# Seven block products for all four token chunks of the gate and up products, with a new order of the additions on VectorE

## What was changed

- `SUMS` becomes `(True, True)`: the unit of chunks 2 and 3 also makes its blocks from seven products. `unit` itself keeps its order.
- The sums of tokens for chunks 2 and 3 are new. GpSimd makes chunk 2's part first (`second_sums`, once chunk 2 is there), then the rest once chunk 3 is there (`more_token_sums`, in pieces of 256 columns). The difference of chunk 3's halves replaces them in place (`other_sum`): two of four by VectorE and two by GpSimd, after the half tile's matmuls have read chunk 3. The sums lie where the high and low parts of `Wqkv` were, and these move to other buffers.
- VectorE: in each unit the additions of bank copies (`gate_0`, `up_1`, `gate_1`) are put ahead of quantisation work or at other places among it, and the next tile's weight sums follow each other. ScalarE's copies move in the same way.
- The weights of the half tile and of tiles 1 and 2 are also loaded early (`early_half`, `early_tiles`) and their maxima taken in the attention of batch 0 (`early_half_max`, `early_tile_max`). The flags of tiles 0 and 1 are made by two transposes on TensorE and a maximum on VectorE (`low_rows`, `low_flags`) instead of by GpSimd.
- The first `down` takes its tiles in another order, the ones kept in SBUF first. VectorE's loop over batches, and tiles 2 and 3 on TensorE, are unrolled.

```diff
+            def held(i, k):
+                return tx[:, 1, i, :, k, :].bitcast(F32).rearrange("p a (e s) -> p e a s", e=2)
+            def second_sums(k):
+                for i, half in ((2, 0), (1, 1)):
+                    hi, lo = (xn[:, 2, part, half * HK + k, :].rearrange("p (e a s) -> p e a s", e=2, a=2)
+                              for part in range(2))
+                    nc.gpsimd.tensor_tensor(held(i, k), hi, lo, ALU.add).then_inc(t_step, 1)
+            def more_token_sums(k):
+                for e in range(2):
+                    base = MADE_FIRST + 22 * k + 11 * e
...
+                    w0, w1 = t1_work[:, 0, :], t1_work[:, 1, :]
+                    nc.gpsimd.tensor_tensor(w1, x(0, k), x(1, k), ALU.add).then_inc(t_step, 1)
+                    nc.gpsimd.tensor_tensor(w0, x(0, HK + k), x(1, HK + k), ALU.add).then_inc(t_step, 1)
+                    pool.wait_ge(t_step, base + 1)
+                    nc.gpsimd.tensor_tensor(split(w1), split(w1), held(2, k)[:, e], ALU.subtract).then_inc(t_step, 1)
+                    pool.wait_ge(t_step, base + 3)
+                    nc.gpsimd.tensor_tensor(w0, w0, w1, ALU.subtract).then_inc(t_step, 1)
+                    nc.gpsimd.tensor_copy(t(0, 0), w1).then_inc(t_step, 1)
+                    pool.wait_ge(t_step, base + 5)
+                    nc.gpsimd.tensor_tensor(t(0, 1), w1, t(0, 0), ALU.subtract).then_inc(t_step, 1)
+                    pool.wait_ge(t_step, base + 6)
+                    nc.gpsimd.tensor_tensor(split(w1), held(1, k)[:, e], split(w0), ALU.subtract).then_inc(t_step, 1)
+                    pool.wait_ge(t_step, base + 7)
+                    nc.gpsimd.tensor_copy(t(2, 0), w1).then_inc(t_step, 1)
+                    nc.gpsimd.tensor_copy(t(1, 0), w0).then_inc(t_step, 1)
+                    pool.wait_ge(t_step, base + 9)
+                    nc.gpsimd.tensor_tensor(t(2, 1), w1, t(2, 0), ALU.subtract).then_inc(t_step, 1)
+                    nc.gpsimd.tensor_tensor(t(1, 1), w0, t(1, 0), ALU.subtract).then_inc(t_step, 1)
+            def other_sum(i, k):
+                w = t3_pool_work
+                nc.gpsimd.tensor_tensor(w, xn[:, 3, 0, k, :], xn[:, 3, 0, HK + k, :], ALU.subtract).then_inc(t3_pool_step, 1)
+                pool.wait_ge(t3_pool_step, 5 * i + 1)
+                nc.gpsimd.tensor_tensor(w, w, xn[:, 3, 1, k, :], ALU.add).then_inc(t3_pool_step, 1)
+                pool.wait_ge(t3_pool_step, 5 * i + 2)
+                nc.gpsimd.tensor_tensor(w, w, xn[:, 3, 1, HK + k, :], ALU.subtract).then_inc(t3_pool_step, 1)
+                pool.wait_ge(t3_pool_step, 5 * i + 3)
+                nc.gpsimd.tensor_copy(xn[:, 3, 0, k, :], w).then_inc(t3_pool_step, 1)
+                pool.wait_ge(t3_pool_step, 5 * i + 4)
+                nc.gpsimd.tensor_tensor(xn[:, 3, 1, k, :], w, xn[:, 3, 0, k, :], ALU.subtract).then_inc(t3_pool_step, 1)
+                pool.wait_ge(t3_pool_step, 5 * i + 5)
+            for i in range(3):
+                early_max(i)
             pool.wait_ge(xhi_ok, 2 * TT)
             pool.wait_ge(xlo_ok, 2 * TT)
             for k in range(HK):
                 token_sums(k)
-            for n in range(IT + HT):
+            pool.wait_ge(xhi_ok, 3 * TT)
+            pool.wait_ge(xlo_ok, 3 * TT)
+            for k in range(HK):
+                second_sums(k)
+            pool.wait_ge(xhi_ok, B * TT)
+            pool.wait_ge(xlo_ok, B * TT)
+            pool.wait_ge(t_step, MADE_FIRST)
+            for k in range(HK):
+                more_token_sums(k)
+            pool.wait_ge(gu_ready, B)
+            for i, k in enumerate(range(T3_DVE, HK)):
+                other_sum(i, k)
+            low_parts(2, 0)
+            for n in range(3, IT + HT):
                 reduce_max(n + QKV, 1 - n % 2)
                 low_parts(n, n % 2)
...
-            SUMS = (True, False)
+            SUMS = (True, True)
+            def low_rows(n, par, bank):
+                pe.wait_ge(lo_sum_ok, 2 * n + 2)
+                for g in range(2):
+                    mm = nc.tensor.transpose(ps[0:1, bank, g * P:(g + 1) * P], lo_sum[:, par, g:g + 1], ident[:, :])
+                mm.then_inc(lo_row_ready, 1)
...
+            def other_sums_made():
+                pe.wait_ge(t3_step, 5 * T3_DVE)
+                pe.wait_ge(t3_pool_step, 5 * (HK - T3_DVE))
...
-            ORDERS = [[NI - 1, NI] + list(range(4, 12)), [1, 2, 3] + list(range(12, 16)), list(range(16, 20))]
-            ALL_TILES = ORDERS[0] + ORDERS[1] + ORDERS[2]
+            BACK_ORDER = [list(range(4, 8)), list(range(8, 12)), [1, 2, 3], list(range(12, 16)), list(range(16, 20))]
+            ALL_TILES = [NI - 1, NI] + [n for group in BACK_ORDER for n in group]
...
+            def early_half_max():
+                dve.wait_ge(early_in_ok, 48)
+                nc.vector.tensor_reduce(early_wmax[:, 0, :], early_half.rearrange("p (g n) -> p g n", g=2), AX_X,
...
                 exponent_biases(b)
+                if isinstance(b, int) and b == 0:
+                    early_tile_max(1)
+                if not more:
+                    gu_scales(0, 0)
                 soft_normalise(b)
                 if more:
                     normalise(b + 2)
                 else:
-                    gu_max(0, 0, half=True)
-                    gu_scales(0, 0)
                     half_errors()
                 qk_low(b + 1)
                 prob_t_low(b)
-            with dve.Fori(0, B - 2) as b:
+                if not more:
+                    low_flags(0, 0, 0)
+            for b in range(B - 2):
                 batch(b)
                 copy_v(b + 1)
                 attn_low(b)
                 v_low(b + 1)
             batch(B - 2, more=False)
-            gu_max(1, 1)
-            copy_v(B - 1, range(0, TT // 2))
             gu_scales(1, 1)
-            copy_v(B - 1, range(TT // 2, TT))
+            copy_v(B - 1)
             off_grid(1, 1)
             for i in (0, 2, 1, 3):
                 weight_sum(1, 1, i)
-            for g in range(2):
-                gu_error(1, 1, g)
             attn_low(B - 2)
             v_low(B - 1)
             row_maxima(B - 1, range(TT))
             exponent_biases(B - 1)
+            for g in range(2):
+                gu_error(1, 1, g)
             soft_normalise(B - 1)
```

The order of the additions on VectorE and of the copies on ScalarE:

```diff
                 nc.vector.tensor_tensor(sig0[r, buf, :], sig0[r, buf, :], mag[r, buf, :],
                                         ALU.mult).then_inc(inter_ok, 1)
-                quantise(j, buf, act_q[r, HALF_SLOT, c * CH:(c + 1) * CH], r)
                 if c == 0:
                     prob_t_low(B - 1)
+                if c == B - 1:
+                    gate_0(1, 0, 1)
+                quantise(j, buf, act_q[r, HALF_SLOT, c * CH:(c + 1) * CH], r)
                 if c == 2:
                     attn_low(B - 1)
+                    low_flags(1, 1, 1)
             dve.wait_ge(attn_lo_ok, B * DT)
+            def other_sum(k):
+                w = t3_work
+                if k > 0:
+                    dve.wait_ge(t3_step, 5 * k)
+                nc.vector.tensor_tensor(w, xn[:, 3, 0, k, :], xn[:, 3, 0, HK + k, :], ALU.subtract).then_inc(t3_step, 1)
+                dve.wait_ge(t3_step, 5 * k + 1)
...
+                nc.vector.tensor_copy(xn[:, 3, 0, k, :], w).then_inc(t3_step, 1)
+                dve.wait_ge(t3_step, 5 * k + 4)
+                nc.vector.tensor_tensor(xn[:, 3, 1, k, :], w, xn[:, 3, 0, k, :], ALU.subtract).then_inc(t3_step, 1)
             def first_half(n, par, before, prepare):
-                if before is not None:
-                    gate_1(*before)
-                gate_0(n, 0, par)
-                if before is not None:
+                if before is None:
+                    dve.wait_ge(t_step, MADE_FIRST + 22 * T3_DVE)
+                    dve.wait_ge(gu_ready, B)
+                    other_sum(0)
+                else:
+                    gate_0(n, 0, par)
                     up_1(*before)
                     inter_1(*before)
-                if prepare:
-                    gu_max(n + 1, 1 - par)
-                else:
-                    dn_max(0, 0, 16, first=True)
-                if before is not None:
                     quantise_1(*before)
+                    if prepare:
+                        gu_max(n + 1, 1 - par)
+                    else:
+                        dn_max(0, 0, 16, first=True)
                     inter_0(*before)
+                gate_1(n, 0, par)
                 if prepare:
                     gu_scales(n + 1, 1 - par)
                 else:
                     dn_scales(0, 0)
                 if before is not None:
                     quantise_0(*before)
+                else:
+                    other_sum(1)
             def second_half(n, par, prepare):
-                gate_1(n, 0, par)
+                gate_0(n, 1, par)
                 if prepare:
                     off_grid(n + 1, 1 - par)
                     weight_sum(n + 1, 1 - par, 0)
-                    weight_sum(n + 1, 1 - par, 2)
```

(104 more changed lines are left out.)

132 lines of the change are left out of this document (85 added, 47 removed).

## The computation

```python
xn = layernorm(x)                                   # x: (4, 512, 1024), no gain or bias
# attention: one head of 256, Wqkv (1024, 768), Wo (256, 1024)
q, k, v = split(xn @ Wqkv + bqkv, 3)
attn = softmax(q @ k.T / sqrt(256)) @ v @ Wo + bo
# feed-forward: w_gate, w_up (2752, 1024), w_down (1024, 2752), all of them -s, 0 or s
gate, up = (xn / 128) @ w_gate.T, (xn / 128) @ w_up.T
q = trunc(clip(silu(gate) * up * 128, -128, 127))   # int8
down = trunc(clip((q @ w_down.T) * 128, -128, 127)) # int8
out = x + attn + down
```

## The kernel as it stood

| | before |
|---|---|
| median of 3 runs | 973.52 us (973.15 to 976.22) |
| the profiled execution's own time | 973.28 us |
| its span in the trace | 971.5 us |
| TensorE (PE) busy | 951.8 us, 98% |
| VectorE (DVE) busy | 771.8 us, 79% |
| ScalarE (ACT) busy | 580.6 us, 60% |
| GpSimd (POOL) busy | 99.5 us, 10% |
| granted TensorE clock, mean | 0.998 |

### Its profile

One profiled execution on the slowest core, in us unless ns is written; L12 is line 12 of the kernel. 1 busy time (PEld: TensorE's weight loads), 2 busy tenths in 40 slices (PEclk: granted clock), 3 DMA queues, 4 the chain that ended last, 5 costly groups with the idle time before them and its releaser, 6 DMA issues.

```text
span 971.5 us, 14047 instructions
## 1 busy us (share of the span) xinstructions
PE 951.8 (98%) x4696; PEld 458.8 (47%) x4696; DVE 771.8 (79%) x1445; ACT 580.6 (60%) x852; POOL 99.5 (10%) x132
## 2 busy tenths in 40 slices
PE   6999999999999999999999999999999999999997
PEld 5556565644444444444444444444444444444443
DVE  7878776567888888888888888888888678888885
ACT  4543435586666666677666666666666655555552
POOL 0049960000000000000000000000000000000000
PEclk9999999999999999999999999999999999999999
DMA  7120200120111111111111111111114584444421
GB/s 263 49 87 1 87 0 23 44 87 2 66 66 65 65 43 65 65 65 65 65 60 34 57 65 65 65 65 65 65 43 152 232 352 153 164 152 151 151 97 45
DMA packets 18307, 85.08 MB, mean 88 GB/s; under 512 B 2272, under 2 KB 3552, under 8 KB 12512
## 3 DMA queue, kind: packets, MB, share of 16 engines
q1 hardware_dynamic: 18272, 84.62, 24.0%
HBM read 65.21 MB, written 18.35 MB: 86 GB/s over the span
## 4 chain that ended last, share of the span: by engine, by line
PE 81%; DVE 10%; ACT 5%; issue 2%; DMA 1%; DVEq 0%; SPq 0%; ACTq 0%
PE ps L674 43%; PE ps L855 15%; PE ps L816 4%; PE ps L511 2%; PE ps L559 2%; PE ps L513 2%; PE ps L515 2%; PE ps L538 2%; DVE gu_in L1008 2%; ACT gu_w L1504 2%; PE ps L524 1%; PE ps L528 1%; PE ps L526 1%; DVE work L1201 1%; ACT work L1582 1%
## 5 line engine op out<-in xcount | busy, mean ns | idle before, releaser
L674 PE MATMUL ps<-xn,gu_w 128*128 128x512 f16 x1680 | 378.4, 379 | 2.1 <-DVE work L1213 1.6
L674 PEld LDWEIGHTS ps<-xn,gu_w 128*128 128x128 f16 x1680 | 162.8, 98 | 203.8 <-DVE work L1213 10.5
L1582 ACT ACTIVATE work<-work 128x512 f32<-128x512 f32 (+1 forms) x88 | 55.4, 629 | 121.8 <-DVE work L1231 98.9
L1201 DVE SCALAR_TENSOR_TENSOR work<-work 128x512 f16<-128x512 f32 (+1 forms) x120 | 83.1, 692 | 4.1
L674 PE MATMUL ps<-xn,gu_s 128*128 128x512 f16 x336 | 79.4, 379 | 0.0
L674 PE MATMUL ps<-tx,gu_s 128*128 128x512 f16 x336 | 76.1, 379 | 0.4 <-DVE work L1208 0.4
L1194 DVE TENSOR_SCALAR work<-work 128x512 f32<-128x512 f32 (+1 forms) x120 | 50.6, 422 | 26.7 <-ACT work L1582 25.7
L855 PE MATMUL ps<-xn,tx 128*128 128x512 f16 x256 | 60.5, 379 | 0.0
L855 PE MATMUL ps<-xn,gu_in 128*128 128x512 f16 x256 | 60.5, 379 | 0.0
L1509 ACT ACTIVATE gu_w<-gu_in,to_unit_n 128x1024 f16<-128x1024 f32 x42 | 48.2, 1148 | 17.1 <-DVE gu_in L1008 17.1
L1197 DVE TENSOR_SCALAR work<-work 128x512 f32<-128x512 f32 (+1 forms) x120 | 51.9, 433 | 4.1
(11 more groups left out here) (185 smaller groups left out, 1645.5 us busy)
## 6 DMA issues: line engine op xcount, KB each, us to landing
gu_in<-w_gu SPq DMA_DIRECT2D x21, 1024.0 KB, 4.8
down_in<-w_down SPq DMA_DIRECT2D x7, 1408.0 KB, 7.4
spill<-act_q SPq DMA_DIRECT2D x19, 512.0 KB, 2.6
xn<-spill SPq DMA_DIRECT2D x4, 2048.0 KB, 10.7
tx<-x_feat SPq DMA_DIRECT2D x8, 1024.0 KB, 5.7
gu_in<-x_tok SPq DMA_DIRECT2D x8, 512.0 KB, 4.0
gu_w<-x_tok SPq DMA_DIRECT2D x8, 512.0 KB, 6.3
out<-tx SPq DMA_DIRECT2D x16, 256.0 KB, 3.1
```

The lines of the kernel that those rows point to most:

```text
L674: mm = nc.tensor.matmul(ps[:, bank, :], w[k], x[k][part], start=(start and k == 0 and part == 0), stop=(k == HK - 1 and part == 1), skip_g ...
L1201: nc.vector.scalar_tensor_tensor(sgn[r, buf, :], tmp[r], ONES_DOWN, sgn[r, buf, :], ALU.subtract, ALU.mult).then_inc(signed_ok, 1)
L1582: nc.scalar.activation(mag[r, buf, :], src, ACT.Abs, scale=scale).then_inc(mag_ok, 1)
```

## Timing with the edit

Change in run time: -2.9%.

The changed kernel took 945.48 us (945.15 to 946.49, 4 runs) against 973.46 us (973.15 to 976.22, 4 runs): ratio 0.9708, 95% interval 0.9696 to 0.972, so 28.0 us less. The profiled execution took 945.15 us with a span of 943.4 us. A second set of runs on another chip gave 945.88 against 973.9 us, ratio 0.9703 (0.9686 to 0.972).

A forecast was written before the change was run, and what follows sets the result against it. TensorE was taken to set the time in the tiles. From 973.5 us, 36.3 came off for the dropped product and 5 was added for VectorE beside GpSimd, giving 942.2; predicted 942 us, range 935 to 953.

The forecast's parts named there:

- The dropped product: In each of 21 tiles, eight matmuls of 0.216 us fewer: 1.73 us a tile, 36.3 us in all, tile at 24.19 us.
- The order keeps TensorE fed: In the tiles, VectorE's 21.47 us fill 89%; each bank addition arrives about 1 us ahead of the matmuls needing it.
- strongest way to slower: In the tiles, VectorE's order becomes a chain: 26.1 us a tile instead of 24.19, 983 us; slower overall given 0.05.
- VectorE beside GpSimd: Last softmax, half tile's quantisation, weight sums and tile 1: VectorE's SBUF operations slow while GpSimd adds, 5 us lost.
- the last softmax: Before the tiles, four normalisations beside GpSimd at 0.6 us extra each: 2.4 us on its path.
- GpSimd done near 215 us: Before the tiles, GpSimd's chunk 2 and 3 sums take some 55 us from about 157 us; needed near 235 us.
- About a microsecond either way: In front of the tiles, early weight maxima and flags through TensorE gain or cost about a microsecond.
- The 25.92 us tile of before: Kernel before: one weight tile's stretch holds 120 matmuls, one per 216 ns, with TensorE setting the time.

## Looking back

### Why the prediction was right, and which of its terms were off

The forecast was 942 us, 935 to 953; it took 945.5 us.

- **The dropped product is the gain, and it was sized right.** The forecast took 8 matmuls of 216 ns from each of 21 tiles, 36.3 us, and put the tile at 24.19 us. The tile is 24.19 us. With chunks 2 and 3 made from eight products again, and the new order kept, the tile was back at 25.92 us and the kernel at 0.9973 of the time before. The main cause of the 28.0 us is this product.
- **The order keeps TensorE fed: right, and it is the condition of the gain.** The forecast laid VectorE's new order out and found each addition about 1 us ahead of its matmuls. In the tile at 400 us of the changed kernel they were done 1.1 to 2.5 us ahead, and TensorE waited 0.2 us for `gate_1` and 0.7 us for `up_1` in the whole run. With the order of before on VectorE and ScalarE the same seven products took 964.4 us, 11.6 us less than the kernel before instead of 28, with a wait of 0.58 us for `gate_1` in every tile. With `gate_1` alone put back behind the quantisation the kernel took 993.0 us, 47 us more than the changed one, and a tile 26.4 us by mean. That is the size that the forecast gave to its strongest way to slower, VectorE's order as a chain (26.1 us a tile, 983 us), and TensorE waited 1.0 us by mean for each `gate_1`. The trace of that run shows the chain: TensorE's product, VectorE's product of it, ScalarE, the quantisation, `gate_1`, and TensorE again. The old order has `gate_1` in the same place and lost less, so what was tested is the order as a whole and this place within it, not every move.
- **VectorE beside GpSimd: right mechanism and about the right size, wrong place.** The forecast took 5 us for it, half of that on the last softmax. With GpSimd's additions taken away (sums replaced by copies, its differences left out) the kernel took 939.8 us instead of 945.9, so it was 6.1 us. The softmax was stretched, first the changed kernel, then the kernel before:

```profile
L1216 DVE TENSOR_SCALAR act_q<-act_q,row_inv 128x512 f32<-128x512 f32 x4 | 3.5, 924 | 0.0
```

```profile
L1062 DVE TENSOR_SCALAR act_q<-act_q,row_inv 128x512 f32<-128x512 f32 x4 | 1.7, 480 | 0.0
```

  But it cost next to nothing, as the half tile's matmuls filled TensorE's time: of the 1.3 us by which the kernel without GpSimd's work came earlier to the tiles than the changed one on the same chip, 0.9 us were there at 60 us already, before any of this. The loss fell at the start of tile 1: VectorE's quantisation came late, the flag for tile 1 stood behind it, and TensorE waited 3.6 us for the flag and ran at the lower clock for 3.4 to 6.8 us. The forecast had GpSimd done near 215 us. Its sums took until 223.8 us, and its two differences of chunk 3, which the forecast did not count, ran from 224.4 to 236.4 us, right beside that quantisation. With these only moved later, the wait for the flag fell to 1.3 us, a wait of 3.4 us for the next addition came in its place, and nothing was gained.
- **"About a microsecond either way" for the early maxima and the flags: the step that was off.** The flags through TensorE are what the 3.6 us wait is on, though the late VectorE is its cause. The early maxima, two reductions of 1.21 and 2.28 us, stand between two halves of VectorE's copy of the first values of the attention. In the profiled execution on the second chip TensorE waited 1.8 us for that copy at 54 us. In that on the first chip it didn't, but 6.8 us at the lower clock from 18 us on had already put it 1.6 us behind. Both reach the tiles 1.6 to 2.1 us later than before. The kernel without GpSimd's work had the same wait and reached them 0.8 us later, and the one with eight products 1.8 us later; no run took the early maxima away, so how much of this they are stays open.
- **The 25.92 us tile of before: not quite full of matmuls.** The forecast took it so. The 20 tiles after tile 1 took 26.0 us by mean: TensorE's weight loads waited for `gate_1` once in each tile (10.5 us in all), and its matmuls 1.6 us at the last one. In the changed kernel these tiles became 2.5 us shorter in all than their dropped matmuls account for, a gain that the forecast did not have.
- **The stage behind the tiles: a term that was missing, 1.9 us.** VectorE's first sum of the down stage waited for the load of the input (`x_feat`); first the changed kernel, then the kernel before:

```profile
764.82 0.75 DVE L1542 SCALAR_TENSOR_TENSOR tx<-ps,descale,tx 128x512 f32<-128x512 f32 x1 [5.58 <-DMA tx<-x_feat]
```

```profile
792.78 0.75 DVE L1363 SCALAR_TENSOR_TENSOR tx<-ps,descale,tx 128x512 f32<-128x512 f32 x1 [4.59 <-PE ps L855]
```

  That is 20.3 us behind the last tile, against 18.2 us in the kernel before, where VectorE waited for TensorE. The load stands in a queue behind the reload of the spilled tiles, which moves at 400 to 450 GB/s for 28 us and now starts 8.9 us before the end of the tiles instead of 12.1. Some 26 us later TensorE waits 0.8 us for a flag and 0.7 us for a quantisation, where the kernel before had one wait of 0.5 us; two of 0.2 us come ahead of them. This is read from the traces; no run took it away.

The terms of the span: -36.3 for the product, +7.1 at tile 1, -2.5 for the waits of before in the later tiles, +1.6 before the tiles, +1.9 behind them, together -28.2 us, and 28.1 measured. The forecast had -36.3 and +5. That it came within 3.5 us of the time is in part luck: the larger loss at tile 1 and the waits that the new order removed offset each other.

### What to carry to other kernels

When a bounding engine loses work, the feeding engine's order has to be laid out again against the shorter stage: what is done ahead of the addition that the next product waits for decides the gain. Here the whole order of before cost 17 us, and one addition put back into its old place within the new order 47 us, so such moves don't add up and the order is laid out as one. Work given to a free engine isn't free if it stretches the operations of the engine that feeds the critical one (6.1 us here); delaying it only moves the collision unless it lands where that engine has slack. Small preparations put "early" on a feeding engine need the same look as the main change.

### What the runs showed of the hardware

- VectorE and GpSimd slow each other when both read SBUF. VectorE's addition of 512 f32 columns took 0.69 us alone. In the kernel with GpSimd's differences moved later, with both engines adding, VectorE's took 1.52 and GpSimd's 1.48 us, and each engine started one every 1.56 us. At the start of tile 1 of the changed kernel VectorE's operations were the stretched ones, while most of GpSimd's took 1.15 to 1.22 us. VectorE's operations with one operand in PSUM didn't change: 0.67 us with GpSimd busy and 0.68 us with it idle (200 to 231 us), against 1.22 and 0.69 us for the one with two operands in SBUF:

```profile
L1360 DVE SCALAR_TENSOR_TENSOR work<-work 64x512 f16<-64x512 f32 x3 | 3.7, 1223 | 0.1
L1243 DVE TENSOR_TENSOR act_q<-ps,act_q 128x512 f16<-128x512 f32 x4 | 2.5, 672 | 0.0
```

```profile
L1327 DVE SCALAR_TENSOR_TENSOR work<-work 64x512 f16<-64x512 f32 x4 | 2.7, 686 | 0.1
L1210 DVE TENSOR_TENSOR act_q<-ps,act_q 128x512 f16<-128x512 f32 x4 | 2.5, 684 | 0.4 <-ACT act_q L1613 0.4
```

  The Trainium skill, SBUF — State Buffer, "Who interferes with whom", says that a VectorE instruction with two SBUF inputs contends with a GpSimd instruction that reads SBUF, and that one with at most one SBUF input, outside the two-port modes, does not. These traces agree.
- A short wait costs more than its length. Around the idle of 3.6 us the granted clock fell to 1.2 GHz: 2.4 us into it and for 6.8 us in one profiled execution, 0.5 us behind its end and for 3.4 us in another of the same kernel. By an estimate from these rows, 5.6 us of matmuls at half clock are 2.8 us lost in the first and 1.7 us in the second. Tile 1 took 31.8 us in both, 7.7 us more than a later tile.
- The same kernel's start varied: 6.8 us at the lower clock from 18 us on in one profiled execution of the changed kernel, none in the other. The one without it was no earlier at the tiles (224.6 against 224.1 us).
